# VectorE copies the turned rows, GpSimd makes all low halves: a move between four engines in a slot-attention kernel

## The chip, the cores and the metric

The kernel runs on the 8 cores of one Trainium2 chip. Each core takes its own eighth of the 1024 tokens as its own and repeats the shared part of the work; the cores exchange nothing. The metric is the device time in microseconds (us) of the slowest core. The kernel before takes 861.94 us (median of 3 runs, 861.35 to 863.11).

## The reference, cut to what matters

Two layers, each attention followed by a gated mixture of feed-forward experts. The part that is touched is the first attention, in which 1024 "slots" attend to 6404 context rows, three times over. The softmax runs over the slots, so each context row (a key) normalises over all 1024 slots, and the sum over keys comes after.

```python
Pn = rmsnorm(P, input_norm_w)                  # P: 6404 x 128
k_proj = Pn @ Wk.T
v_proj = Pn @ Wv.T
for _ in range(3):
    sn = rmsnorm(slots, slot_norm_w)           # slots: 1024 x 128
    q_proj = sn @ Wq.T
    scores = einsum('bkd,bmd->bkm', q_proj, k_proj) * SCALE
    attn = softmax(scores, axis=-2)            # over the slots
    attn = attn / (sum(attn, axis=-1) + EPS)
    updates = einsum('bkm,bmd->bkd', attn, v_proj)
    slots = gru_cell(updates, slots, ...)
...
ctx = _layernorm(context, ln_g, ln_b)          # of the later attention,
kv = ctx @ Wkv                                 # over the same 6404 rows
```

## The kernel before

A prologue normalises and turns the context. Then `slot_attention` makes three passes over the context in 51 key tiles of 128 rows. The first two passes hold all 1024 slots; the third holds only the core's own 128. After it come the first experts, the second attention and the second experts, which the change doesn't touch.

In the first two passes a key tile j goes through these steps; the order on each engine is the order of the code, and semaphores join the engines.

- TensorE, `scores(j)`: six matmuls of 512 columns (lines 673 to 675, operands split in a high and a low half of 16 bits) into one of two pairs of PSUM banks. They are issued three tiles ahead and wait until the exponentials of tile j-2 are out of the pair (line 656).
- VectorE, `shift(j)`: the maximum over 1024 columns (933) and the shift from it (936).
- ScalarE, `exps(j)`: the exponentials with their sum (821), into one of four buffers.
- VectorE, `scaled(j)`: the reciprocal of the sum (944), the low halves of columns 0 to 191 of the exponentials (950), and the low half `vl` of the scaled row (953). Line 953 waits for ScalarE's high half `vh` (827, `rows_high`), which waits for the reciprocal.
- GpSimd: the low halves of columns 192 to 1023 (912). The exponentials are 32-bit; the high half is read in place as their upper 16 bits, the low half is the difference.
- TensorE, `values(j)`: three rounds of eight matmuls of 129 columns, with `vh` (696), `vl` (700) and the low halves (707).

VectorE's order is `shift(j + 1)`, then `scaled(j)`. In the last two tiles of a pass the cut between VectorE and GpSimd lies at column 608, not 192.

Beside this, 23 of the context tiles are normalised for the second attention in each of the first two passes, one with every second key tile, j = 0, 2, ..., 44 (the rest in the third pass). ScalarE makes the high half (813), GpSimd the 32-bit value (884) and from it the low half (888). TensorE turns both by matmuls with the identity (716, 717) into bank 7; `turn_ln` comes one key tile later. ScalarE copies the 256 turned columns out (808, `turned_ln`), four key tiles after the tile's rows. One bank holds one turned tile, so a turn waits for the copy of the turn before it (line 715).

Of the kernel before, what the change touches and what calls it, by code (L numbers as in the profile page):

```python
# [9 lines left out]
ALU = mybir.AluOpType  # L10
# [4 lines left out]
P = 128  # L15
# [7 lines left out]
UT = -(-M // P)  # L23
# [21 lines left out]
def top(ap):  # L45

    return ap.bitcast(BF16).rearrange("p (n b) -> p b n", b=2)[:, 1, :]
# [515 lines left out]
def slot_attention(k, scope, sq):  # L563


    nc, ps, slots = k.nc, k.ps, k.slots
    wvi = k.wvi
    whh = [k.slot_w[:, D * (6 + n):D * (7 + n)] for n in range(3)]
    qh, ql, e, el, t, slots_ready = sq.qh, sq.ql, sq.e, sq.el, sq.t, sq.slots_ready
    LEAD = 3  # L570

    CUT, LAST_CUT = 192, 608

    def cut(j):

        return CUT if j < UT - 2 else LAST_CUT

    mx, nb, sums, rec = (k.sb(f"slot_{n}", [P, R, 1], FP32, scope) for n in ("mx", "nb", "sums", "rec"))
    vh, vl = (k.sb(n, [P, R, D + 1], FP16, scope) for n in ("slot_vh", "slot_vl"))
# [55 lines left out]
    def ln_tile(it, j):  # L635

        return LN_TILES[it].get(j)

    def ln_bank(it):
        return 5 if own_only(it) else 7  # L640

    with nc.Block() as block:
        @block.tensor
        def _(pe):
            for it in range(NITER):
# [64 lines left out]
                def turn_ln(n):  # L710
                    if n is None:
                        return
                    pe.wait_ge(nl_ready, n + 1)
                    if n >= 1:
                        pe.wait_ge(nt_done, n)
                    pe.matmul(ps[:, ln_bank(it), 0:P], k.n_rows[:, n, 0, :], k.ident_h[:, :], start=True, stop=True)
                    pe.matmul(ps[:, ln_bank(it), P:2 * P], k.n_rows[:, n, 1, :], k.ident_h[:, :], start=True, stop=True).then_inc(nt_ps, 1)
# [23 lines left out]
                if own:  # L741
                    for j in range(UT + 1):
                        if j + LEAD < UT:
                            scores(j + LEAD)
                        if j >= 1:
                            early_gates(j - 1)
                            values(j - 1)
                        turn_ln(ln_tile(it, j - 3))
                        if j >= UT - AWAKE_LAST:

                            pe.wait_ge(nt_done, UT)
                            keep_awake(k, pe, ln_bank(it), 1 if j + LEAD < UT else 3 if j < UT else AWAKE_LAST)
                else:
                    for j in range(UT):
                        early_gates(j)
                        if j == UT - 1:
                            last_values()
                        else:
                            values(j)
                        if j + LEAD < UT:  # L760
                            scores(j + LEAD)
                        turn_ln(ln_tile(it, j - 1))

                for i in tiles(it):

# [27 lines left out]
        @block.scalar  # L793
        def _(act):
            for it in range(NITER):
                n0, own = it * UT, own_only(it)
                if it:
                    act.preload_act_table_set("natural_log_exp_and_others")
                    for h in range(2):
                        sq.square(act, it, h)  # L800
                    sq.roots(act, it, (0, 1))
                    sq.highs(act, it)

                def turned_ln(n):
                    if n is None:
                        return
                    act.wait_ge(nt_ps, n + 1)
                    act.activation(k.n_t[:, n, :, :], ps[:, ln_bank(it), 0:2 * P].rearrange("p (a n) -> p a n", a=2),
                                   ACT.Copy).then_inc(nt_done, 1)

                def ln_high(n):
                    if n is not None:
                        act.activation(k.n_rows[:, n, 0, :], k.rows[:, n, 0:D], ACT.Identity, bias=k.lnm[:, n:n + 1],
                                       scale=k.lnr[:, n:n + 1]).then_inc(nh_ready, 1)

                def exps(j):
                    b = pair(it, j)
                    act.wait_ge(nb_ready, n0 + j + 1)
                    if j >= R:
                        act.wait_ge(pv_done, n0 + j - R + 1)  # L820
                    act.activation(e[:, j % R, :].rearrange("p (h n) -> p h n", h=2), ps[:, b:b + 2, :],  # L821
                                   ACT.Exp, bias=nb[:, j % R, :], accum_out=sums[:, j % R, :]).then_inc(exp_done, 1)

                def rows_high(j):

                    act.wait_ge(rec_ready, n0 + j + 1)
                    act.activation(vh[:, j % R, :], k.rows[:, j, :], ACT.Copy, scale=rec[:, j % R, :]).then_inc(vh_ready, 1)  # L827

                if own:
                    for j in range(UT + 1):  # L830
                        if j < UT:
                            exps(j)
                        if j >= 1:
                            rows_high(j - 1)
                        turned_ln(ln_tile(it, j - 6))
                        ln_high(ln_tile(it, j))
                else:
                    for j in range(UT):
                        exps(j)
                        rows_high(j)  # L840
                        turned_ln(ln_tile(it, j - 4))
                        ln_high(ln_tile(it, j))
                act.preload_act_table(ACT.Sigmoid)
                if it == 0:
                    act.activation(k.tg[:, :], k.gates[:, :], ACT.Tanh)

                r, z, hn_r, n_t, u_t, z_not = t
                g0, width = gates_before(it), halves(it)[0].stop
                last = len(halves(it)) - 1

                def new(h, at):
                    act.wait_ge(rh_ready, g0 + h + 1)
                    act.activation(ps[:, GR + h, 0:width], hn_r[:, at], ACT.Tanh, bias=k.cols[:, C_BIN:C_BIN + 1]).then_inc(n_ready, 1)

                if not own:
                    for i in tiles(it):
                        if u_on_act(i):
                            act.wait_ge(den_ready, dens_before(it) + i // 3 + 1)
                            act.activation(n_t[:, tile(i)], acc[i][:, 0:D], ACT.Copy, scale=den[:, 1, i:i + 1]).then_inc(u_act, 1)
                for h, at in enumerate(halves(it)):  # L860
                    act.wait_ge(ut_ps, g0 + h + 1)
                    act.activation(u_t[:, at], ps[:, GN + h, 0:width], ACT.Copy).then_inc(ut_sb, 1)
                for h, at in enumerate(halves(it)):
                    act.wait_ge(r_ps, g0 + h + 1)
                    act.activation(r[:, at], ps[:, GR + h, 0:width], ACT.Sigmoid, bias=k.bsum[:, 0:1]).then_inc(r_ready, 1)
                    if h:
                        new(h - 1, halves(it)[h - 1])

                    act.wait_ge(z_ps, g0 + h + 1)
                    act.activation(z[:, at], ps[:, GZ + h, 0:width], ACT.Sigmoid, bias=k.bsum[:, 1:2]).then_inc(z_ready, 1)  # L870
                new(last, halves(it)[last])
            act.preload_act_table(ACT.Sqrt)
# [48 lines left out]
        def _(dve):  # L921
            m_chain, g_chain = Chain(dve, m_dve), Chain(dve, g_dve)
            for it in range(NITER):
# [14 lines left out]
                def scaled(j):  # L938
                    q = j % R
                    dve.wait_ge(exp_done, n0 + j + 1)  # L940
                    if j >= R:

                        dve.wait_ge(pv_done, n0 + j - R + 1)
                    dve.reciprocal(rec[:, q, :], sums[:, q, :]).then_inc(rec_ready, 1)  # L944
                    if own:
                        if j % 2:
                            dve.tensor_tensor(el[:, q, 0:TO], e[:, q, 0:TO], top(e[:, q, 0:TO]), ALU.subtract).then_inc(el_dve, 1)
                        return
                    at = slice(0, cut(j))
                    dve.tensor_tensor(el[:, q, at], e[:, q, at], top(e[:, q, at]), ALU.subtract)  # L950
                    dve.wait_ge(rec_ready, n0 + j + 1)
                    dve.wait_ge(vh_ready, n0 + j + 1)
                    dve.scalar_tensor_tensor(out=vl[:, q, :], in0=k.rows[:, j, :], scalar=rec[:, q, :],
                                             in1=vh[:, q, :], op0=ALU.mult, op1=ALU.subtract).then_inc(vl_ready, 1)

                ahead = 2 if own else 1
                for j in range(ahead):
                    shift(j)
                for j in range(UT):
                    if own:  # L960
                        scaled(j)
                    if j + ahead < UT:
                        shift(j + ahead)
                    if not own:
                        scaled(j)


                r, z, hn_r, zh, u_t, z_not = t
# [719 lines left out]
```

## Time and profile before

| What | Value |
| --- | --- |
| Median of 3 runs | 861.94 us |
| The profiled execution | 860.04 us |
| Its span on core 1, the slowest | 858.3 us |
| First pass, first to last exponential | about 53 to 196 us |
| Second pass | about 220 to 364 us |
| Granted TensorE clock | 0.996 to 1.000 on all cores |

The profile is read from core 1. An engine's busy share tells little here, since in the two passes all four engines work on each tile in turn, and the matmuls' ends are modelled, so that start-to-start times of TensorE are to be read instead of durations. The two passes have the same pattern, which repeats every two key tiles; one such stretch, from 119 to 128 us, is shown below engine by engine. In it, the key tile whose `L912` starts at 119.28 is an odd one (call it o), the one at 121.19 is even (e = o + 1, with the extra work for the second attention), and the one at 125.00 is o + 2.

### The profile page before, as it was taken

The page shows a single profiled execution, that of the slowest core. Times are in us where ns is not written, and L with a number is a line of the kernel's source. Part 1 is how long each engine was busy: PE and PEld are TensorE (multiplying, and loading weights), DVE is VectorE, ACT ScalarE, POOL GpSimd, SP SyncE. Part 2 cuts the span into 40 slices and gives each one's busy share as a digit, 9 for nine tenths or more (in the row PEclk, how much of TensorE's full clock was granted, in tenths as well). Part 3 has the DMA queues.
Part 4 walks back from the last instruction along what each step waited for, and adds up shares of the span by engine and source line. Part 5 has one row for each costly group of instructions (what it writes and reads, how often), then busy time and mean ns, then how long its engine had stood idle before and what let it go on. Part 6 is the DMA issues. An engine that isn't in the chain of part 4 may idle for free. (4 is left out here: it accounts for less than half of the span.)

```text
span 858.3 us, 16778 instructions; the slowest of 8 cores (854.2 to 858.3 us)
## 1 busy us (share of the span) xinstructions
PE 813.6 (95%) x6147; PEld 488.3 (57%) x6147; DVE 597.4 (70%) x1299; ACT 485.8 (57%) x1005; POOL 464.9 (54%) x584
## 2 busy tenths in 40 slices
PE   3689999999999999999999989999999999999998
PEld 1567666774567676744554657655444444444458
DVE  5879999995999999949997469675666276521123
ACT  4856666665666666658998554434333433444441
POOL 3437777762577777517886016545445544556620
PEclk9999999999999999999999999999999999999999
DMA  8900000000000000000000800000000000000000
GB/s 208 278 28 2 2 1 2 2 3 1 1 2 2 2 2 1 2 1 2 1 2 1 294 1 2 1 1 2 1 1 1 0 1 1 1 1 0 1 1 4
DMA packets 11265, 18.37 MB, mean 21 GB/s; under 512 B 944, under 2 KB 10672, under 8 KB 10800
## 3 DMA queue, kind: packets, MB, share of 16 engines
q1 hardware_dynamic: 11184, 17.32, 6.8%
q8 instruction: 48, 0.79, 0.4%
q14 instruction: 33, 0.27, 0.1%
HBM read 17.25 MB, written 0.07 MB: 20 GB/s over the span
## 5 line engine op out<-in xcount | busy, mean ns | idle before, releaser
L1566 POOL TENSOR_TENSOR x_exps_lo<-x_exps 128x512 f16<-128x512 f32 (+2 forms) x204 | 170.9, 841 | 181.1 <-ACT x_exps L1550 141.7
L1550 ACT ACTIVATE x_exps<-ps 128x512 f32<-128x512 f32 (+2 forms) x255 | 130.1, 512 | 181.1 <-PE ps L1483 180.5
L912 POOL TENSOR_TENSOR slot_exps_lo<-slot_exps 128x832 f16<-128x832 f32 (+1 forms) x102 | 157.9, 1548 | 81.6 <-ACT slot_exps L821 81.6
L933 DVE TENSOR_REDUCE slot_mx<-ps 128x1 f32<-128x1024 f32 x153 | 185.8, 1215 | 13.5 <-PE ps L675 12.1
L821 ACT ACTIVATE slot_exps<-ps,slot_nb 128x1024 f32<-128x1024 f32 x153 | 168.8, 1104 | 10.7 <-DVE slot_nb L936 9.2
L1588 DVE TENSOR_REDUCE run_max<-ps 128x1 f32<-128x512 f32 (+1 forms) x208 | 130.4, 664 | 51.9 <-PE ps L1456 49.7
L827 ACT ACTIVATE slot_vh<-ctx_rows,slot_rec 128x129 f16<-128x129 f32 x153 | 61.3, 401 | 103.6 <-DVE slot_rec L944 103.6
L673 PE MATMUL ps<-slot_qh,ctx_rms_t_hi 128*128 128x512 f16 x302 | 114.6, 380 | 3.3 <-ACT slot_exps L821 3.1
L674 PE MATMUL ps<-slot_ql,ctx_rms_t_hi 128*128 128x512 f16 x302 | 114.5, 379 | 0.0
L675 PE MATMUL ps<-slot_qh,ctx_rms_t_lo 128*128 128x512 f16 x302 | 114.5, 379 | 0.0
L950 DVE TENSOR_TENSOR slot_exps_lo<-slot_exps 128x192 f16<-128x192 f32 (+1 forms) x102 | 97.8, 959 | 0.0
L1579 DVE TENSOR_TENSOR x_exps_lo<-x_exps 128x512 f16<-128x512 f32 (+1 forms) x51 | 33.2, 652 | 83.9 <-PE ps L1495 73.0
L1492 PE MATMUL ps<-x_exps,ctx_ln_rows 128*128 128x512 bf16 (+2 forms) x255 | 87.5, 343 | 0.0
L1493 PE MATMUL ps<-x_exps,ctx_ln_rows 128*128 128x512 bf16 (+2 forms) x255 | 87.1, 341 | 0.0
L1483 PE MATMUL ps<-q_shifted_hi,ctx_ln_t 128*128 128x512 f16 (+2 forms) x255 | 85.7, 336 | 0.0
L1495 PE MATMUL ps<-x_exps_lo,ctx_ln_rows 128*128 128x512 f16 (+2 forms) x255 | 85.3, 334 | 0.2 <-POOL x_exps_lo L1566 0.2
L1482 PE MATMUL ps<-q_shifted_lo,ctx_ln_t 128*128 128x512 f16 (+2 forms) x255 | 85.5, 336 | 0.0
L1481 PE MATMUL ps<-q_shifted_hi,ctx_ln_t 128*128 128x512 f16 (+2 forms) x255 | 85.3, 335 | 0.1
L700 PE MATMUL ps<-slot_vl,slot_exps 128*128 128x129 f16 x851 | 73.8, 221 | 6.0 <-POOL slot_vl L905 0.9
L696 PE MATMUL ps<-slot_vh,slot_exps 128*128 128x129 f16 x851 | 73.1, 221 | 0.1
L707 PE MATMUL ps<-slot_vh,slot_exps_lo 128*128 128x129 f16 x851 | 73.2, 221 | 0.0
L1456 PE MATMUL ps<-ctx_ln_t,q_hi 128*128 128x512 f16 (+1 forms) x208 | 69.3, 372 | 1.0 <-ACT q_hi L1529 0.5
(247 smaller groups left out, 1228.4 us busy)
## 6 DMA issues: line engine op xcount, KB each, us to landing
ffn_w<-in_ffn_w SPq DMA_DIRECT2D x1, 6144.0 KB, 21.9
ffn_w<-in_ffn_w SPq DMA_DIRECT2D x1, 4224.0 KB, 21.2
ctx_rows<-in_ctx SPq DMA_DIRECT2D x1, 1024.0 KB, 11.0
ctx_rows<-in_ctx SPq DMA_DIRECT2D x1, 896.0 KB, 10.6
ctx_rows<-in_ctx SPq DMA_DIRECT2D x1, 768.0 KB, 6.9
slot_w<-in_slot_w SPq DMA_DIRECT2D x1, 576.0 KB, 9.9
x_rows<-in_x SPq DMA_DIRECT2D x1, 512.0 KB, 6.8
ctx_rows<-in_ctx SPq DMA_DIRECT2D x1, 512.0 KB, 8.9
```

Source lines behind the costliest of these rows:

```text
L673: pe.matmul(o, k.pth[:, tile(j)], qh[:, half(h)], start=True, stop=False)
L674: pe.matmul(o, k.pth[:, tile(j)], ql[:, half(h)], start=False, stop=False)
L675: ins = pe.matmul(o, k.ptl[:, tile(j)], qh[:, half(h)], start=False, stop=True)
L821: act.activation(e[:, j % R, :].rearrange("p (h n) -> p h n", h=2), ps[:, b:b + 2, :], ACT.Exp, bias=nb[:, j % R, :], accum_out=sums[:, j ...
L912: pool.tensor_tensor(el[:, q, at], e[:, q, at], top(e[:, q, at]), ALU.subtract).then_inc(el_ready, 1)
L933: m_chain(dve.tensor_reduce(mx[:, q, :], ps[:, b:b + 2, :], AX.XY, ALU.max))
L950: dve.tensor_tensor(el[:, q, at], e[:, q, at], top(e[:, q, at]), ALU.subtract)
L1492: pe.matmul(o, k.n_rows[:, j, 0, :], eh, start=j == 0, stop=False)
L1493: pe.matmul(o, k.n_rows[:, j, 1, :], eh, start=False, stop=False)
L1550: act.activation(e[:, u % R, 0:w], ps[:, u % NSB, 0:w], ACT.Exp).then_inc(exp_done, 1)
L1566: pool.tensor_tensor(el[:, q, 0:w], e[:, q, 0:w], top(e[:, q, 0:w]), ALU.subtract).then_inc(pool_low, 1)
L1588: dve.tensor_reduce(runmax[:, h, g:g + 1], ps[:, bank(use), 0:keys], AX.X, ALU.max).then_inc(side_free, 1)
```

## The change

In the first two passes, GpSimd makes the low halves of all 1024 columns (the cut at 192 becomes 0), except in the last two tiles, where the cut stays at 608. VectorE copies the 256 turned columns, at the end of the tile's `scaled`, where ScalarE did. TensorE turns two key tiles after the rows and not one. The third pass keeps ScalarE's copy. The number of matmuls and the amounts of data stay the same.

```diff
-    CUT, LAST_CUT = 192, 608
+    LAST_CUT = 608
     def cut(j):
-        return CUT if j < UT - 2 else LAST_CUT
+        return 0 if j < UT - 2 else LAST_CUT
...
-                        turn_ln(ln_tile(it, j - 1))
+                        turn_ln(ln_tile(it, j - 2))
...
                         exps(j)
                         rows_high(j)
-                        turned_ln(ln_tile(it, j - 4))
                         ln_high(ln_tile(it, j))
...
-                    at = slice(0, cut(j))
-                    dve.tensor_tensor(el[:, q, at], e[:, q, at], top(e[:, q, at]), ALU.subtract)
+                    if cut(j):
+                        at = slice(0, cut(j))
+                        dve.tensor_tensor(el[:, q, at], e[:, q, at], top(e[:, q, at]), ALU.subtract)
...
+                def turned_ln(n):
+                    if n is None:
+                        return
+                    dve.wait_ge(nt_ps, n + 1)
+                    dve.tensor_scalar(k.n_t[:, n, :, :], ps[:, ln_bank(it), 0:2 * P].rearrange("p (a n) -> p a n", a=2),
+                                      1.0, None, ALU.mult).then_inc(nt_done, 1)
...
                     if not own:
                         scaled(j)
+                        turned_ln(ln_tile(it, j - 4))
```

VectorE's order before, over two key tiles in the middle of the first pass (`slot_mx` is the maximum, `slot_rec` the reciprocal, `slot_vl` the low half of the scaled row):

```order
153 L933 TENSOR_REDUCE slot_mx<-ps 128x1
154 L936 TENSOR_SCALAR slot_nb<-slot_mx 128x1
155 L944 RECIPROCAL slot_rec<-slot_sums 128x1
156 L950 TENSOR_TENSOR slot_exps_lo<-slot_exps 128x192
157 L953 SCALAR_TENSOR_TENSOR slot_vl<-ctx_rows,slot_rec,slot_vh 128x129
158 L933 TENSOR_REDUCE slot_mx<-ps 128x1
159 L936 TENSOR_SCALAR slot_nb<-slot_mx 128x1
160 L944 RECIPROCAL slot_rec<-slot_sums 128x1
161 L950 TENSOR_TENSOR slot_exps_lo<-slot_exps 128x192
162 L953 SCALAR_TENSOR_TENSOR slot_vl<-ctx_rows,slot_rec,slot_vh 128x129
```

And now (the line numbers are those of the changed kernel: 932, 935 and 943 stand for 933, 936 and 944):

```order
157 L932 TENSOR_REDUCE slot_mx<-ps 128x1
158 L935 TENSOR_SCALAR slot_nb<-slot_mx 128x1
159 L943 RECIPROCAL slot_rec<-slot_sums 128x1
160 L953 SCALAR_TENSOR_TENSOR slot_vl<-ctx_rows,slot_rec,slot_vh 128x129
161 L960 TENSOR_SCALAR ctx_ln_t<-ps 128x256
162 L932 TENSOR_REDUCE slot_mx<-ps 128x1
163 L935 TENSOR_SCALAR slot_nb<-slot_mx 128x1
164 L943 RECIPROCAL slot_rec<-slot_sums 128x1
165 L953 SCALAR_TENSOR_TENSOR slot_vl<-ctx_rows,slot_rec,slot_vh 128x129
```

The low halves are gone from VectorE in both tiles, and in the even tile the copy stands between the low half of the scaled row and the next maximum. ScalarE's order before, in the first pass:

```order
L821 ACTIVATE slot_exps,slot_sums<-ps,slot_nb 128x1024
L827 ACTIVATE slot_vh<-ctx_rows,slot_rec 128x129
L808 ACTIVATE ctx_ln_t<-ps 128x256
L813 ACTIVATE ctx_ln_rows<-ctx_rows,ctx_ln_m,ctx_ln_r 128x128
L821 ACTIVATE slot_exps,slot_sums<-ps,slot_nb 128x1024
L827 ACTIVATE slot_vh<-ctx_rows,slot_rec 128x129
```

The row with line 808 is gone after the change; the rest of ScalarE's order stands as it was.

## Rows read from the trace of the kernel before

**Rows 1.** The page, part 1: busy us, share, instructions of each engine.

```profile
PE 813.6 (95%) x6147; PEld 488.3 (57%) x6147; DVE 597.4 (70%) x1299; ACT 485.8 (57%) x1005; POOL 464.9 (54%) x584
```

**Rows 2.** Waits, 53 to 205 us: who waited for whom, total us, times, longest.

```profile
PEld ps L700 <- DVE slot_vl L953: 6.5, 23, 0.3
```

**Rows 3.** Timeline of TensorE: start us, duration, engine, line, count in the row.

```profile
123.60 0.22 PE L716 MATMUL ps<-ident_h,ctx_ln_rows 128*128 128x128 f16 x1
...
123.72 0.62 PE L696 MATMUL ps<-slot_vh,slot_exps 128*128 128x129 f16 x8
...
124.17 0.62 PE L700 MATMUL ps<-slot_vl,slot_exps 128*128 128x129 f16 x8
...
125.08 0.38 PE L673 MATMUL ps<-slot_qh,ctx_rms_t_hi 128*128 128x512 f16 x1
...
126.37 0.62 PE L696 MATMUL ps<-slot_vh,slot_exps 128*128 128x129 f16 x8
...
127.11 0.63 PE L700 MATMUL ps<-slot_vl,slot_exps 128*128 128x129 f16 x8
```

**Rows 4.** Timeline of GpSimd, 119 to 126 us; in brackets the idle time before.

```profile
119.28 1.57 POOL L912 TENSOR_TENSOR slot_exps_lo<-slot_exps 128x832 f16<-128x832 f32 x1 [0.60 <-ACT slot_exps L821]
121.19 1.57 POOL L912 TENSOR_TENSOR slot_exps_lo<-slot_exps 128x832 f16<-128x832 f32 x1 [0.34 <-ACT slot_exps L821]
122.75 0.56 POOL L884 TENSOR_SCALAR ctx_ln_f<-ctx_rows,ctx_ln_r,ctx_ln_m 128x128 f32<-128x128 f32 x1
123.97 0.43 POOL L888 TENSOR_TENSOR ctx_ln_rows<-ctx_ln_f,ctx_ln_rows 128x128 f16<-128x128 f32 x1 [0.66 <-ACT ctx_ln_rows L813]
125.00 1.57 POOL L912 TENSOR_TENSOR slot_exps_lo<-slot_exps 128x832 f16<-128x832 f32 x1 [0.60 <-ACT slot_exps L821]
```

**Rows 5.** Timeline of VectorE, 119 to 124 us.

```profile
119.50 1.56 DVE L950 TENSOR_TENSOR slot_exps_lo<-slot_exps 128x192 f16<-128x192 f32 x1
120.99 0.34 DVE L953 SCALAR_TENSOR_TENSOR slot_vl<-ctx_rows,slot_rec,slot_vh 128x129 f16<-128x129 f32 x1
121.25 1.21 DVE L933 TENSOR_REDUCE slot_mx<-ps 128x1 f32<-128x1024 f32 x1
...
122.57 0.16 DVE L944 RECIPROCAL slot_rec<-slot_sums 128x1 f32<-128x1 f32 x1
122.65 0.34 DVE L950 TENSOR_TENSOR slot_exps_lo<-slot_exps 128x192 f16<-128x192 f32 x1
123.28 0.36 DVE L953 SCALAR_TENSOR_TENSOR slot_vl<-ctx_rows,slot_rec,slot_vh 128x129 f16<-128x129 f32 x1 [0.29 <-ACT slot_vh L827]
```

**Rows 6.** Timeline of ScalarE, 122 to 124 us.

```profile
122.77 0.41 ACT L827 ACTIVATE slot_vh<-ctx_rows,slot_rec 128x129 f16<-128x129 f32 x1 [1.66 <-DVE slot_rec L944]
123.08 0.36 ACT L808 ACTIVATE ctx_ln_t<-ps 128x256 f16<-128x256 f32 x1
123.34 0.48 ACT L813 ACTIVATE ctx_ln_rows<-ctx_rows,ctx_ln_m,ctx_ln_r 128x128 f16<-128x128 f32 x1
123.73 1.10 ACT L821 ACTIVATE slot_exps<-ps,slot_nb 128x1024 f32<-128x1024 f32 x1
```

**Rows 7.** Groups by shape, whole span: count, busy us, mean ns, idle before.

```profile
L912 POOL TENSOR_TENSOR slot_exps_lo<-slot_exps 128x832 f16<-128x832 f32 x98 | 154.3, 1575 | 76.0 <-ACT slot_exps L821 76.0
...
L912 POOL TENSOR_TENSOR slot_exps_lo<-slot_exps 128x416 f16<-128x416 f32 x4 | 3.5, 879 | 5.6 <-ACT slot_exps L821 5.6
```

**Rows 8.** Timeline: VectorE beside GpSimd at 28 us, VectorE alone at 200 us.

```profile
27.79 3.50 POOL L301 TENSOR_SCALAR ctx_rows<-ctx_rows,ctx_rms_v 128x128 f32<-128x128 f32 x6 [4.48 <-DVE ctx_rms_v L362]
...
28.09 1.87 DVE L379 SCALAR_TENSOR_TENSOR ctx_rms_t_lo<-ps,ctx_rms_t_hi 128x512 f16<-128x512 f32 x3
...
199.78 0.84 DVE L985 TENSOR_SCALAR slot_exps<-ps,slot_den 128x128 f32<-128x128 f32 x3
```

**Rows 9.** Timeline of VectorE and GpSimd, the first key tile.

```profile
53.88 1.80 POOL L912 TENSOR_TENSOR slot_exps_lo<-slot_exps 128x832 f16<-128x832 f32 x1 [14.84 <-ACT slot_exps L821]
...
54.55 1.28 DVE L953 SCALAR_TENSOR_TENSOR slot_vl<-ctx_rows,slot_rec,slot_vh 128x129 f16<-128x129 f32 x1 [0.30 <-ACT slot_vh L827]
```

## The prediction

> **What bounds the kernel now.** I first read the page's busy shares: TensorE 95%, VectorE 70%, ScalarE 57%, GpSimd 54% [rows 1]. That makes TensorE the bound on average, but its durations are modelled, so I went on to the waits of the first pass. The entry that repeats there is TensorE's: it waits for `slot_vl`, 23 times and 6.5 us, about 0.28 us each [rows 2]. That is once in every two key tiles, and 22 more times in the second pass. So something else sets the pace and TensorE pays for it once per pair of tiles.
>
> The timelines give the pace. `L912` of odd tiles starts at 119.28 and at 125.00 [rows 4]: 5.72 us for two tiles. TensorE's own work in a pair comes from starts: six score matmuls 1.29 (125.08 to 126.37), a round of eight value matmuls 0.45 (123.72 to 124.17), the two turns 0.12 (123.60 to 123.72) [rows 3]. That is 2 x 1.29 + 6 x 0.45 + 0.12 = 5.40 us, 5.41 with unrounded starts. The other 0.3 is the wait: 0.74 from 126.37 to 127.11 where a free round takes 0.45 [rows 3]. TensorE could save 0.31 us a pair and no more.
>
> What does set 5.72? VectorE's `L950` covers only 192 columns and takes 0.34 us at 122.65, but 1.56 us at 119.50 [rows 5]. Beside the long one runs GpSimd's `L912`, 119.28 to 120.85 [rows 4]; `L950` ends just after it, and VectorE's next instruction starts at 120.99, 0.14 after GpSimd's end. It is the same for `L953` in the first tile: 1.28 us, until `L912` has ended [rows 9]. So a VectorE operation with two inputs from SBUF stands still while GpSimd reads SBUF. From there I follow the ring of the odd tile: `L912` 1.57, release 0.14, `L953` to `L933` 0.26 (120.99 to 121.25), `L933` to the reciprocal of the even tile 1.32, to ScalarE's `L827` 0.20 (122.57 to 122.77), to `L808` 0.31, to `L813` 0.26, to the next odd tile's `L821` 0.39, and from it to the next `L912` 1.27 (123.73 to 125.00) [rows 4 to 6]. The sum is 5.72 us, all of the pair: this ring sets the pace, and it goes through all engines but TensorE.
>
> **The change part by part.**
>
> GpSimd's 1024 columns. Not in the trace. From 416 to 832 columns the time grows from 879 to 1575 ns [rows 7], 1.67 ns a column, so 1575 + 192 x 1.67 = 1896 ns; in proportion to 832 columns it would be 1575 x 1024 / 832 = 1938. I take 1.90, the slope being between two rows of the same line: +0.33 a tile. It lies on the ring, since `L953` of the odd tile, which needs `vh` some 0.7 us after its reciprocal, falls inside `L912` and waits for all of it.
>
> The Trainium skill speaks against this part: its page "SBUF — State Buffer", section "Who interferes with whom", calls the pair of ports that VectorE shares with GpSimd an exclusive lock, which the loser waits out for the whole instruction, and lets a VectorE instruction with two SBUF inputs meet a GpSimd one that reads. The trace agrees, 1.56 against 0.34 us [rows 5]. By that rule removing `L950` doesn't free VectorE; it only passes the wait on to `L953`. Had I counted the 0.34 us tile alone, as work with nothing in its way, the pair would come out at TensorE's 5.41.
>
> `L950` gone. On the ring the instruction that stood still was `L950`, and `L953` came 0.26 after it. Now `L953` itself stands still and `L933` follows 0.14 after GpSimd's end. Gain 0.26 a pair. The other `L950` of the pair (0.34) is off the ring: it hides in the wait for `vh` of 0.29 behind it [rows 5].
>
> ScalarE's copy gone. `L808` to `L813` is 0.26 of the ring, in the even tile [rows 6]. Gain 0.26.
>
> The odd ring is then 5.72 + 0.33 - 0.26 - 0.26 = 5.53 us.
>
> VectorE's copy, 256 columns out of PSUM. Not in the trace either. By starts, three 128-column copies out of PSUM run in 0.84 us, each 0.34 long, so 0.25 apart; three 512-column operations in 1.87, each about 0.68, so 0.60 apart [rows 8]. Between them 256 columns lie at 0.25 + 128/384 x 0.35 = 0.37 us; the bounds are 0.25 and 0.60. It is not on the odd ring, but makes a second ring, of the even tile: `L912` 1.90, release 0.14, copy 0.37, `L933` to the reciprocal 1.32, to `L827` 0.20, to the next `L821` 0.31, to the next `L912` 1.27: 5.51 us. It is nearly as long as the first. Without cover it costs one for one from a copy of 0.39 on. Does the even `L953` meet GpSimd at all? It comes 0.71 after its reciprocal (122.57 to 123.28) [rows 5], at 4.05 into the ring, while the even `L912` ends at about 4.1. So it is just caught, and this ring can also be a little shorter than written, not longer.
>
> The turn one tile later. The turn stands 5.4 us, not 2.7, behind its rows and two tiles, not three, ahead of its copy, which needs nothing newer than it; TensorE's turn waits for the copy before, which VectorE makes in the tile between. No cost; without this edit, a turn would meet a copy issued in the same tile and stop TensorE there. No DMA is issued by any moved step, and SP's and GpSimd's queues hold none here.
>
> GpSimd's total: 2 x 1.90 + 0.56 + 0.43 = 4.79 us a pair [rows 4], under 5.53. It has 0.7 us of slack, which the wait at `L888` (0.66 now) may use: this wait shrinks as GpSimd arrives there later. At 2.1 us for 1024 columns, which no row supports, the ring would be as long as now.
>
> **The sum.** The new pace is the longest of 5.53 (odd ring), 5.51 (even ring) and 5.41 (TensorE): 5.53, 0.19 less than 5.72. How many pairs? 23 tiles in each pass have second work, and TensorE's wait comes 23 times in the first [rows 2]; I leave out one pair at either end, where the pattern forms and fades: 21. Two passes: 42 x 0.19 = 8.0 us. For the first tile of each pass, whose `L953` already stands still [rows 9] and whose `L912` gets longer, I take 0.1 off: 7.8 us. The five last tiles of a pass have no second work and are near TensorE's pace before and after (5.53 - 0.39 = 5.14 is below it). The profiled execution took 860.04 us (span 858.3), so it goes to 852.2; the median of the runs is 1.9 above it, and 861.94 goes to 854.1.
>
> **The rivals.**
>
> A, TensorE's floor: `L953` isn't held for the whole of `L912`, or slips in ahead of it (the operation that comes first isn't stopped: `L912` took 1.80 and not 1.57 where a VectorE operation came ahead [rows 9]). Then 5.41 a pair, 42 x 0.31 = 13.0 us, 848.9 us. Against it stands that `L953` needs `vh`, 0.7 us after the reciprocal, while `L912` needs only the exponentials.
>
> B, slower: the copy is held by GpSimd too. It follows the even `L953`, exactly where GpSimd goes from `L912` to `L884`. It would wait for `L884`, 0.44 at least (its 0.56 less the 0.12 that VectorE costs it), so the even ring becomes 5.51 + 0.44 = 5.95, 0.23 over 5.72: 42 x 0.23 = 9.7 us slower, 871.6. With part of it hidden, 866. It decides from 0.21 us of waiting or of copy above 0.37. Against it: three operations of `L379`, with PSUM and one SBUF input, take their 0.68 each while GpSimd reads SBUF throughout [rows 8], and maxima out of PSUM take 1.21 beside `L912` as well [rows 4, 5].
> The Trainium skill's page "VectorE: DVE Perf Modes", section "Why PSUM operands drop a tier", keeps an operation with a PSUM operand from the mode that takes both ports, which is against B; the rows just named agree as far as they go.
>
> C, given back: the copy costs 0.45 to 0.6, or the rings meet badly, since four paths are within 0.1 us of each other (5.53, 5.51, 5.41, and the maximum of the even tile finds its scores ready by less than 0.1 us in my reckoning). Then 5.6 to 5.72, so 0 to 5 us faster, 857 to 862 us.
>
> **How the numbers follow.** The forecast (5.48 to 5.58 a pair, 852 to 856.5 us) gets 0.55, A 0.17, C 0.15, B 0.13. What a measurement of this kernel can tell from no change is about 0.2%, 1.7 us. All of the forecast and of A is faster, and of C some 0.08; 0.06 of C is the same and 0.01 slower; B is slower. So 0.80, 0.06, 0.14. The range leaves out B and the far end of A: 848.5 to 862.
>
> **What would show it.** The starts of `L912` in odd tiles 5.53 apart; each 1.90 long; `L953` in odd tiles some 1.2 us long and ending 0.15 behind `L912`; the copy's start to the next maximum's 0.37; ScalarE's `L827` to `L821` 0.70 apart in even tiles. TensorE's wait for `slot_vl` remains, of about 0.1 us instead of 0.3. I am wrong if the copy is longer than 0.5 us beside GpSimd, if `L912` is over 2.0, or if TensorE shows no wait at all.

## The result and the profile after

The changed kernel takes 851.37 us (median of 4 runs, 849.24 to 852.86) against 861.94 us (861.35 to 863.11) for the kernel before in the same comparison: a ratio of 0.9873, 95% interval 0.9844 to 0.9903. That is 10.6 us faster by the medians. Forecast were 7.8 us and 854.1 us; the range of 848.5 to 862 holds the time. The profiled execution took 849.24 us, its span 847.5 us on core 7, 10.8 less than the span before. In some executions the cores of one die or of both run at a lower granted clock and take some per cent longer, so these are left out of the times and ratios given here, and where nearly every execution had such cores (e5 to e8), single cores with a granted clock of 0.98 and more are read.

The gain sits in the two passes that were touched. On the page of the changed kernel VectorE is less busy (551.8 us, before 597.4) and GpSimd more (493.7, before 464.9 [rows 1]):

```profile
PE 806.0 (95%) x6147; PEld 489.5 (58%) x6147; DVE 551.8 (65%) x1247; ACT 473.1 (56%) x959; POOL 493.7 (58%) x584
```

By groups (count, busy us, mean ns), GpSimd's operation on 1024 columns takes 1893 ns, VectorE's copy 416 ns, and `L953`, which was 360 ns before over the same 102, 597 ns:

```profile
L911 POOL TENSOR_TENSOR slot_exps_lo<-slot_exps 128x1024 f16<-128x1024 f32 x98 | 185.5, 1893 | 55.2 <-ACT slot_exps L821 55.0
...
L953 DVE SCALAR_TENSOR_TENSOR slot_vl<-ctx_rows,slot_rec,slot_vh 128x129 f16<-128x129 f32 x102 | 60.9, 597 | 54.1 <-ACT slot_vh L827 54.1
...
L960 DVE TENSOR_SCALAR ctx_ln_t<-ps 128x256 f16<-128x256 f32 x46 | 19.1, 416 | 0.0
```

TensorE's wait for `slot_vl`, 23 times in the first pass before [rows 2], is all but gone (waits from 53 to 200 us: total, times, longest):

```profile
PEld ps L700 <- DVE slot_vl L953: 0.5, 2, 0.4
```

The timelines of GpSimd, VectorE and ScalarE at the place that answers to [rows 4 to 6]. The odd tile's `L911` starts at 122.44, that of the next odd tile at 127.89:

```profile
122.44 1.89 POOL L911 TENSOR_TENSOR slot_exps_lo<-slot_exps 128x1024 f16<-128x1024 f32 x1
124.84 1.89 POOL L911 TENSOR_TENSOR slot_exps_lo<-slot_exps 128x1024 f16<-128x1024 f32 x1 [0.50 <-ACT slot_exps L821]
...
127.89 1.89 POOL L911 TENSOR_TENSOR slot_exps_lo<-slot_exps 128x1024 f16<-128x1024 f32 x1 [0.18 <-ACT slot_exps L821]
...
123.07 0.16 DVE L943 RECIPROCAL slot_rec<-slot_sums 128x1 f32<-128x1 f32 x1
123.77 0.71 DVE L953 SCALAR_TENSOR_TENSOR slot_vl<-ctx_rows,slot_rec,slot_vh 128x129 f16<-128x129 f32 x1 [0.54 <-ACT slot_vh L827]
124.41 1.21 DVE L932 TENSOR_REDUCE slot_mx<-ps 128x1 f32<-128x1024 f32 x1
125.66 0.15 DVE L935 TENSOR_SCALAR slot_nb<-slot_mx 128x1 f32<-128x1 f32 x1
125.73 0.16 DVE L943 RECIPROCAL slot_rec<-slot_sums 128x1 f32<-128x1 f32 x1
126.44 0.44 DVE L953 SCALAR_TENSOR_TENSOR slot_vl<-ctx_rows,slot_rec,slot_vh 128x129 f16<-128x129 f32 x1 [0.54 <-ACT slot_vh L827]
126.80 0.41 DVE L960 TENSOR_SCALAR ctx_ln_t<-ps 128x256 f16<-128x256 f32 x1
127.14 1.21 DVE L932 TENSOR_REDUCE slot_mx<-ps 128x1 f32<-128x1024 f32 x1
...
125.93 0.40 ACT L827 ACTIVATE slot_vh<-ctx_rows,slot_rec 128x129 f16<-128x129 f32 x1 [1.17 <-DVE slot_rec L943]
126.24 0.48 ACT L813 ACTIVATE ctx_ln_rows<-ctx_rows,ctx_ln_m,ctx_ln_r 128x128 f16<-128x128 f32 x1
126.63 1.09 ACT L821 ACTIVATE slot_exps<-ps,slot_nb 128x1024 f32<-128x1024 f32 x1
```

The pair now takes 5.45 us, before 5.72. The ring of the odd tile adds up: `L911` 1.89 (122.44 to 124.33), release 0.08 (to 124.41), maximum to reciprocal 1.32, to `L827` 0.20, to `L813` 0.31, to `L821` 0.39, to the next `L911` 1.26: 5.45. And 42 pairs x 0.27 us are 11.3 us. The passes show them: by their own ends, the first pass went from 145.2 us (first exponential at 52.59, weights of the last tile at 197.8) to 139.5 us (53.00 to 192.5), 5.7 less, and the second gained as much between its first and last exponentials (141.4 us before, 135.7 now). The whole program gained a little less than the passes, 10.8 us in the two profiled spans.

### The profile page after: what moved, and what is told of

It reads as the page before. It is cut to its first block and busy times, and to the rows that moved or that the text cites. A ratio compares the mean times of both kernels' runs of the same rounds, so it can differ in the third digit from the quotient of the medians.

```text
span 847.5 us, 16680 instructions; the slowest of 8 cores (842.6 to 847.5 us)
## 1 busy us (share of the span) xinstructions
PE 806.0 (95%) x6147; PEld 489.5 (58%) x6147; DVE 551.8 (65%) x1247; ACT 473.1 (56%) x959; POOL 493.7 (58%) x584
## 5 line engine op out<-in xcount | busy, mean ns | idle before, releaser
L1574 POOL TENSOR_TENSOR x_exps_lo<-x_exps 128x512 f16<-128x512 f32 (+2 forms) x204 | 171.0, 841 | 181.1 <-ACT x_exps L1558 141.4
L911 POOL TENSOR_TENSOR slot_exps_lo<-slot_exps 128x1024 f16<-128x1024 f32 (+1 forms) x102 | 189.0, 1853 | 60.4 <-ACT slot_exps L821 60.2
L821 ACT ACTIVATE slot_exps<-ps,slot_nb 128x1024 f32<-128x1024 f32 x153 | 168.4, 1101 | 10.9 <-DVE slot_nb L935 9.4
L827 ACT ACTIVATE slot_vh<-ctx_rows,slot_rec 128x129 f16<-128x129 f32 x153 | 61.3, 401 | 104.6 <-DVE slot_rec L943 104.6
L953 DVE SCALAR_TENSOR_TENSOR slot_vl<-ctx_rows,slot_rec,slot_vh 128x129 f16<-128x129 f32 x102 | 60.9, 597 | 54.1 <-ACT slot_vh L827 54.1
```

The costliest lines, as they stand in the source:

```text
L911: pool.tensor_tensor(el[:, q, at], e[:, q, at], top(e[:, q, at]), ALU.subtract).then_inc(el_ready, 1)
L1574: pool.tensor_tensor(el[:, q, 0:w], e[:, q, 0:w], top(e[:, q, 0:w]), ALU.subtract).then_inc(pool_low, 1)
```

## Experiments

The theory to be tested: one ring through GpSimd, VectorE and ScalarE sets the pace of the pair, the copy gave 0.26 us to it by leaving ScalarE, and the cut gives as much as it takes. The rivals: VectorE's total work; shares that simply add up; TensorE as the only bound by now.

**e1: the cut alone.** The changed kernel without the copy's move and without the later turn. The edits of e1 to e3 are against the changed kernel.

```diff
-                        turn_ln(ln_tile(it, j - 2))
+                        turn_ln(ln_tile(it, j - 1))
...
                         rows_high(j)
+                        turned_ln(ln_tile(it, j - 4))
                         ln_high(ln_tile(it, j))
...
                         scaled(j)
-                        turned_ln(ln_tile(it, j - 4))
```

> The changed kernel with ScalarE's copy and the turn one tile later undone, so that of the change only the cut is left: GpSimd makes all 1024 columns, VectorE none. Theory (the ring of the odd tile sets the pace: L911 1.89, release 0.08, next maximum to reciprocal 1.32, L827 0.20, L813 0.31, L821 0.39, next L911 1.26, in all 5.45 us for two tiles in the changed kernel): ScalarE's copy puts its 0.26 back on the ring, 5.71 us a pair, as before (5.72). Time within 2 us of before, about 11 us above the changed kernel. Rival 1 (VectorE's busy time sets the pace, and what helped was to take 0.34 and 1.56 us of L950 off it): VectorE is as free as in the changed kernel or freer, so 851 us or less. Rival 2 (shares add up): some 4 to 8 us faster than before.

Measured: a ratio to before of 1.0009 (0.9993 to 1.0024): no change, to 0.25%. The pair takes 5.71 to 5.72 us as before. VectorE had 98 of its `L950` less (busy 557.7 us, before 597.4) and TensorE still waited for `slot_vl` 23 times in the first pass. The timeline of VectorE and of GpSimd (whose row holds two operations, the odd tile's and the even tile's):

```profile
123.09 1.19 DVE L954 SCALAR_TENSOR_TENSOR slot_vl<-ctx_rows,slot_rec,slot_vh 128x129 f16<-128x129 f32 x1 [0.54 <-ACT slot_vh L827]
124.21 1.21 DVE L933 TENSOR_REDUCE slot_mx<-ps 128x1 f32<-128x1024 f32 x1
...
122.24 3.81 POOL L912 TENSOR_TENSOR slot_exps_lo<-slot_exps 128x1024 f16<-128x1024 f32 x2 [0.60 <-ACT slot_exps L821]
```

The low half of the scaled row (here line 954) has taken the place of `L950` behind GpSimd: 1.19 us instead of about 0.35. On the ring the cut costs 0.32 (1.89 for 1.57) and gives 0.26 + 0.06: nothing is left. Rivals 1 and 2 fall.

**e2: the copy alone.** With the later turn; the cut is at 192 again.

```diff
-        return 0 if j < UT - 2 else LAST_CUT
+        return 192 if j < UT - 2 else LAST_CUT
```

> The changed kernel with the cut put back to 192 columns on VectorE: of the change only the copy on VectorE and the later turn are left. Theory (rings): GpSimd's operation is 1.57 again, but L950 is back, once a pair stands still behind it, and its 0.34 and the copy's 0.34 now both come ahead of a maximum in the even tile. Odd ring 5.72 less 0.26 is 5.46, the even tile's path with L950, the wait for vh, L953 and the copy is longer and I reckon 5.6 to 5.7 a pair: 1 to 4 us faster than before. Rival 1 (VectorE's busy time): 0.34 a pair more work on VectorE, 42 x 0.34 = 14 us slower than before. Rival 2 (shares add up, ScalarE's 0.26 is a gain by itself): 42 x 0.26 = 11 us faster.

Measured: 851.73 us, ratio 0.9876 (0.9857 to 0.9896). This is the whole gain of the change. Of the two figures in the expectation the odd ring's 5.46 was right, and my reckoning of 5.6 to 5.7 for the even tile was wrong: only a few pairs take 5.6 to 5.8. VectorE, ScalarE and GpSimd of this kernel:

```profile
118.89 1.05 DVE L950 TENSOR_TENSOR slot_exps_lo<-slot_exps 128x192 f16<-128x192 f32 x1
119.86 0.34 DVE L953 SCALAR_TENSOR_TENSOR slot_vl<-ctx_rows,slot_rec,slot_vh 128x129 f16<-128x129 f32 x1
120.13 1.21 DVE L932 TENSOR_REDUCE slot_mx<-ps 128x1 f32<-128x1024 f32 x1
...
121.45 0.16 DVE L943 RECIPROCAL slot_rec<-slot_sums 128x1 f32<-128x1 f32 x1
...
121.65 0.41 ACT L827 ACTIVATE slot_vh<-ctx_rows,slot_rec 128x129 f16<-128x129 f32 x1 [1.14 <-DVE slot_rec L943]
...
118.15 1.57 POOL L911 TENSOR_TENSOR slot_exps_lo<-slot_exps 128x832 f16<-128x832 f32 x1 [0.25 <-ACT slot_exps L821]
...
123.61 1.57 POOL L911 TENSOR_TENSOR slot_exps_lo<-slot_exps 128x832 f16<-128x832 f32 x1 [0.30 <-ACT slot_exps L821]
```

From 118.15: 1.57 to GpSimd's end, 0.14 to `L953`, 0.27 to the maximum, 1.32 to the reciprocal, 0.20 to `L827`, and so on to 123.61, 5.46 us. In this stretch VectorE has no gap left, and it has more work than before (busy 605.3 us, before 597.4), and yet the kernel is 1.2% faster. With e1, where less work brought nothing, this shows that VectorE's amount of work wasn't what counted. No run makes the later turn alone. In the kernel before, the turn at 123.60 [rows 3] came 0.21 after the start of the score matmul ahead of it, which is the usual distance, so the turn held nothing up there; that it would bring nothing alone is read from that and not shown.

**e3: the turn back at one tile.** The changed kernel otherwise.

```diff
-                        turn_ln(ln_tile(it, j - 2))
+                        turn_ln(ln_tile(it, j - 1))
```

> The changed kernel with TensorE's turn back at one key tile after the rows instead of two. Theory: then TensorE reaches turn n at about the time when VectorE only starts the copy of turn n-1 (both belong to the same key tile), and waits for it at L715; TensorE stands some 0.3 to 0.5 us once a pair: 5.7 to 5.9 us a pair, 857 to 870 us. Rival (the later turn is not needed, as the low half of the rows is long ready): 851 us, no wait of L716 for the copy.

Measured: ratio 1.009 (1.0065 to 1.0114), slower than before and 2.2% slower than the changed kernel; 5.84 us a pair. TensorE stops at the turn for the copy of the turn before, 22 times in the first pass (VectorE's copy, then TensorE):

```profile
122.08 0.41 DVE L960 TENSOR_SCALAR ctx_ln_t<-ps 128x256 f16<-128x256 f32 x1
...
122.64 0.22 PE L716 MATMUL ps<-ident_h,ctx_ln_rows 128*128 128x128 f16 x1 [0.25 <-DVE ctx_ln_t L960]
```

TensorE is ready at about 122.23 and turns at 122.64, 0.15 after the copy's end. The smallest edit of the diff is thus the one that VectorE's copy can't do without; the cut can, as e1 shows.

**e4: no low halves on VectorE, and nobody in its place.** The kernel before, with ScalarE's copy, without `L950` except in the last two tiles; columns 0 to 191 stay zero, so that part of the result is left out.

```diff
-    CUT, LAST_CUT = 192, 608
+    LAST_CUT = 608
...
-        return CUT if j < UT - 2 else LAST_CUT
+        return 0 if j < UT - 2 else LAST_CUT
...
+                    if cut(j):
-                    at = slice(0, cut(j))
-                    dve.tensor_tensor(el[:, q, at], ...)
+                        at = slice(0, cut(j))
+                        dve.tensor_tensor(el[:, q, at], ...)
...
-                    at = slice(cut(j), T)
+                    at = slice(cut(j) or 192, T)
+                    if j == 0:
+                        pool.memset(el[:, :, 0:192], 0.0)
```

> The kernel before without VectorE's low halves of columns 0 to 191, which nobody makes (they stay zero): that part of the result is left out. GpSimd keeps its 832 columns, ScalarE its copy, TensorE its turn. Theory (ring): 5.72 less 0.26 (L950 to L953) less 0.06 (release 0.08 in place of 0.14) is 5.40, under TensorE's own 5.41 to 5.44: TensorE sets the pace and shows no wait; about 849 to 851 us. It says what the removal is worth if GpSimd doesn't have to take the columns over. If the changed kernel is bound by TensorE already, the two are equal; if by the ring (5.45), this one is 0 to 2 us faster. Rival (ScalarE's copy has to go for any gain): near 861 us.

Measured: 850.56 us, ratio 0.9859 (0.984 to 0.9879), 5.43 to 5.44 us a pair. So leaving `L950` out is worth all of the gain too, if GpSimd's operation doesn't grow for it; e1 shows that the growth takes it back. The ring would allow 5.40. I read the 5.43 as TensorE's own pace: it shows no wait for `slot_vl` here, and its starts have no gap. The changed kernel stands 0.01 to 0.02 us above it, less than these runs can tell apart.

**e5, e6, e7: TensorE made lighter.** The score matmul with the low half of the queries (line 674) is left out in the first two passes, in the changed kernel, in the kernel before and in e2's.

```diff
-                        pe.matmul(o, k.pth[:, tile(j)], ql[:, half(h)], start=False, stop=False)
+                        if own:
+                            pe.matmul(o, k.pth[:, tile(j)], ql[:, half(h)], start=False, stop=False)
```

> The changed kernel with one of the three score matmuls of each half (line 674, the low half of the queries) left out in the first two passes, so that part of the result is missing: TensorE has 4 x 0.215 = 0.86 us less in two key tiles, 4.57 instead of 5.43. Theory (the ring of the odd tile is still the bound, at 5.45): the pace stays at 5.4 to 5.45 a pair and the time within 2 us of the changed kernel. Rival (TensorE alone is the bound by now, with the ring clearly shorter): up to 42 x 0.86 = 36 us faster, near 815 us.

> The kernel before with the same matmuls left out (part of the result is missing). Theory: its pace was set by the ring, not by TensorE, so it stays at 5.72 a pair and at about 862 us, although TensorE has 36 us less to do. Rival (TensorE at 95% busy is what bounds it): some 30 us faster.

> The kernel with only VectorE's copy and the later turn (cut at 192) and the same matmuls left out (part of the result is missing). It shows which of the two versions has the shorter ring once TensorE is out of the way. Theory: 1.57 + 0.14 + 0.26 + 1.32 + 0.20 + 0.31 + 0.39 + 1.26 = 5.45 a pair, the same as in the changed kernel, so both end within 2 us of each other: the cut gives and takes the same amount. If the cut does help behind TensorE, this one is slower than e5.

e5: 842.9 and 846.3 us on cores 4 and 5, where the changed kernel's cores took 842.6 to 847.5. Over all executions, the cores at 0.99 and more have a median of 844.3 us, the changed kernel's of 847.5: some 3 us less, where the rival asks for 36. With 0.86 us less for TensorE in every pair, the pair stays at 5.45 and TensorE waits (waits from 53 to 200 us, core 5):

```profile
PEld ps L697 <- ACT slot_vh L828: 14.6, 48, 0.4
PEld ps L701 <- DVE slot_vl L954: 12.6, 28, 0.8
```

e7: 842.5 to 847.2 us on cores 0, 1, 4 and 5, 5.40 to 5.46 a pair with a few of 5.6 to 5.8. The ring is as long with the cut at 192 as with the cut at 0. So the ring sets the pace of both, and TensorE's 5.43 lies right behind it in the kernels that have all their matmuls. The rival that TensorE alone is the bound by now falls.

e6 went against theory and rival: *less* work on TensorE made the kernel before about 40 us slower: 900.0 us on core 2 at a clock of 0.991, where the cores of the kernel before took 854 to 861 at such a clock. Most pairs take 7.12 us, some 5.4 to 6.1. GpSimd, VectorE, ScalarE and TensorE of core 2 (line 951 is `L950`, 954 is `L953`, 913 is `L912`, 822 is `L821`):

```profile
117.80 1.57 POOL L913 TENSOR_TENSOR slot_exps_lo<-slot_exps 128x832 f16<-128x832 f32 x1 [0.59 <-ACT slot_exps L822]
119.53 1.57 POOL L913 TENSOR_TENSOR slot_exps_lo<-slot_exps 128x832 f16<-128x832 f32 x1 [0.16 <-ACT slot_exps L822]
...
117.83 1.75 DVE L951 TENSOR_TENSOR slot_exps_lo<-slot_exps 128x192 f16<-128x192 f32 x1
119.51 1.74 DVE L954 SCALAR_TENSOR_TENSOR slot_vl<-ctx_rows,slot_rec,slot_vh 128x129 f16<-128x129 f32 x1
...
118.26 1.10 ACT L822 ACTIVATE slot_exps<-ps,slot_nb 128x1024 f32<-128x1024 f32 x1
...
121.31 0.63 PE L701 MATMUL ps<-slot_vl,slot_exps 128*128 128x129 f16 x8 [1.97 <-DVE slot_vl L954]
```

With scores that are ready earlier, ScalarE finishes the even tile's exponentials at 119.36, just as GpSimd ends with the odd tile's (119.37). GpSimd goes on with the next 832 columns 0.16 later (119.53; 0.34 in the kernel before [rows 4]), and catches `L953` as well (119.51, 1.74 us instead of 0.34). VectorE stands still twice in a row. In the kernel before the same `L953` started at 120.99, 0.20 ahead of GpSimd's next operation [rows 4, 5], and got through. That the earlier scores are what moved the engines against each other is my reading of the rows; the second stall is in them. So with two VectorE operations in a tile that GpSimd can hold, the pace hangs on which of the engines comes first.

**e8: the copy alone, with the early turn.** e2 with e3's edit.

> Only the copy on VectorE, with the cut at 192 and the turn at one key tile after the rows. Theory: as in the early turn before, TensorE waits at L716 for the copy of the turn before, since VectorE makes it in the same key tile: 5.6 to 5.9 a pair, 855 to 870 us. Rival: the copy comes earlier here, as GpSimd's operation is shorter, and TensorE doesn't wait: 851 us.

Measured: 861.4 to 865.9 us on cores 0 to 3 (clock 0.998 to 1), 5.84 a pair, as in e3. VectorE's copy needs the later turn with either cut.

## Why the prediction was right, and where it was off

- **What bounds the kernel.** Right. The ring was read off the rows as 5.72, and in e1, e2, the changed kernel and e5 the same ring with its terms exchanged gives the measured pace to 0.01: 5.72, 5.46, 5.45 and 5.45. It failed in e6, where it promised 5.72 and 7.12 came: the ring holds only as long as the engines meet in the same order.
- **GpSimd's 1024 columns.** 1.90 forecast from the slope, 1.89 measured.
- **The release: the step that failed.** I took 0.14 us from GpSimd's end to VectorE's next instruction from [rows 4, 5], where the blocked operation was `L950` and the next one `L953`. With `L953` blocked it is 0.08 (124.33 to 124.41). [Rows 9] showed that very case: `L953` ended 0.15 after GpSimd, where `L950` ended 0.21 after it, and I didn't use it. This term is 0.06 of the 0.08 a pair by which the forecast pace of 5.53 was too slow, 2.5 us in 42 pairs; the time itself fell 2.8 us further than forecast. The other 0.02 a pair come from 1.89 for 1.90 and 1.26 for 1.27.
- **The 42 pairs, and the 0.2 us off for the first tiles.** The count fits: 21 x 0.27 = 5.7 us a pass, and the first pass gained 5.7. No loss for the first tiles is to be seen in that. But the medians of the whole program gained 10.6 us, not 11.3, so a count that was right for the passes was a little high for the program.
- **VectorE's copy.** 0.37 forecast from start to start, 0.34 measured (126.80 to 127.14). GpSimd didn't hold it: it starts at 126.80 right behind the even `L953`, and its 46 instances take 408 to 424 ns, while GpSimd's `L883` reads SBUF. Rival B (871.6 us) did not come about, nor did C, which needed a copy of 0.45 to 0.6 or a poor meeting of the rings.
- **The even ring.** 5.51 forecast; with 1.89, 0.08, 0.34, 1.32, 0.20, 0.31 and 1.26 it is 5.40 now, behind the odd one.
- **`L953` in odd tiles some 1.2 us long.** It is blocked as said and ends 0.15 behind GpSimd, but takes 0.71, since it starts only 1.33 after `L911`. The length of a blocked operation says when it was issued, not what it costs; its end does.
- **TensorE's wait of 0.1 us a pair.** Wrong with the release: 5.45 less TensorE's own 5.43 leaves 0.02. The prediction named no wait at all as a sign that it is wrong, and with 2 waits for `slot_vl` left in the first pass it came close to that; only e5 tells that the ring, and not TensorE, still sets the pace.
- **The parts.** The sum was made over all edits at once, and it hides what the runs show: the cut's measured terms (+0.32, -0.26, -0.06) cancel, and the copy's -0.26 is the gain. Had I closed the ring for each edit by itself, the prediction would have said that the cut brings nothing: with its own terms (+0.33, -0.26) the cut alone even costs 0.07 a pair.
- **Rival A** (TensorE's floor, 848.9 us) reckoned with 5.41; the floor is 5.43 in e4, and the changed kernel nearly lies on it. The measured 851.4 lies between forecast and A, just below the forecast's own 852 to 856.5, as 5.45 lies below its 5.48 to 5.58. A's reason, that `L953` isn't held or slips in ahead, is not what happened: it was held until `L911` ended. A also said that the operation that comes first isn't stopped; the last section shows what the recorded starts can tell of that.

## What to carry to other kernels

Where several engines hand one tile round, write out the ring from one start to the same start a period later and check that the terms add up to the period; then close it again for every edit alone, not only for their sum. An operation that is moved off an engine is a gain only if it stood on that ring: here a copy of 0.36 us off ScalarE was worth 1.2%, and 192 columns moved from VectorE to GpSimd nothing. Before giving GpSimd a longer operation, look for the next two-input VectorE operation that will run into it: here `L953` inherited the wait of `L950`.

## What the runs showed of the hardware

- A VectorE operation with two SBUF inputs that starts within a GpSimd one that reads SBUF stands still until that ends: 0.34 us became up to 1.75. A blocked 192-column `L950` ended 0.21 after GpSimd, a blocked 129-column `L953` 0.15. The maxima and the copy, with their one input in PSUM, were not held (1.20 to 1.23 us for all 153 maxima, 0.41 to 0.42 for all 46 copies of the changed kernel).
- Which of two operations waits can't be read from the recorded starts when they lie close together. In the kernel before, GpSimd's `L912` starts 0.03 ahead of `L950` in the first key tile of either pass; in the first pass GpSimd waits (1.80 us instead of 1.57), in the second VectorE does (1.75 instead of 0.34):

```profile
53.88 1.80 POOL L912 TENSOR_TENSOR slot_exps_lo<-slot_exps 128x832 f16<-128x832 f32 x1 [14.84 <-ACT slot_exps L821]
53.91 0.34 DVE L950 TENSOR_TENSOR slot_exps_lo<-slot_exps 128x192 f16<-128x192 f32 x1
...
221.76 1.57 POOL L912 TENSOR_TENSOR slot_exps_lo<-slot_exps 128x832 f16<-128x832 f32 x1 [10.82 <-ACT slot_exps L821]
221.79 1.75 DVE L950 TENSOR_TENSOR slot_exps_lo<-slot_exps 128x192 f16<-128x192 f32 x1
```

- In e6 `L954` starts at 119.51, 0.02 ahead of GpSimd's 119.53, and waits; a lead of 0.20 was enough in the kernel before [rows 4, 5], and one of 0.06 in e3, where GpSimd's `L887` then took 0.57 us instead of 0.43. In e6 the VectorE operation ahead of `L954` ended only at 119.58, after GpSimd's start, which may be why its lead didn't count; no run tests that.

```profile
104.28 0.36 DVE L953 SCALAR_TENSOR_TENSOR slot_vl<-ctx_rows,slot_rec,slot_vh 128x129 f16<-128x129 f32 x1 [0.90 <-ACT slot_vh L827]
...
104.34 0.57 POOL L887 TENSOR_TENSOR ctx_ln_rows<-ctx_ln_f,ctx_ln_rows 128x128 f16<-128x128 f32 x1 [0.21 <-ACT ctx_ln_rows L813]
```

- Taking 0.86 us of matmuls out of each pair made a kernel slower by some 40 us (e6), with a second VectorE operation of each pair standing still behind GpSimd.
